# Pairwise-interaction tower on eight cores: smaller, contiguous weight transfers, earlier gathers and three filler matmuls

## The chip, the cores and the metric

The program runs on all 8 cores of one Trainium2 chip, cores 0 to 3 on one die and 4 to 7 on the other. Each core does the same work on its own 128 of the 1024 batch rows and reads the whole set of weights from memory; the cores exchange nothing. The metric is the device time of the slowest core in microseconds (us).

## The reference

40 embedding tables are read by index, which gives `x` of 128 rows x 40 fields x 128 numbers on each core. For each of the 780 pairs of fields there is a 128x128 matrix, and the pair's result is one number per row:

```
p = x[:, row, :]                              # row < col, 780 pairs
q = x[:, col, :]
z = jnp.einsum('bnd,end,bne->bn', p, kernel, q)
h = jnp.concatenate([z, dense_ctx], axis=1)   # 780 + 16 columns
h = jnp.maximum(h @ W_top1 + b_top1, 0.0)     # 796 -> 512
h = jnp.maximum(h @ W_top2 + b_top2, 0.0)     # 512 -> 256
y = h @ W_top3                                # 256 -> 1
```

All is in float32. The 780 matrices are 51 MB of the 56 MB that each core reads.

## The kernel before

**Units.** Four pairs make a unit: 195 units, 128 x 512 numbers of weights each (256 KB). Pairs are ordered so that field j is first needed late when j is high: unit 0 needs fields 1 to 3, field 12 comes with unit 16, field 16 with unit 30, field 18 with unit 38.

**TensorE (PE)** multiplies the transposed field q by the unit's weights into one of six PSUM banks (line 504, function `unit`). 32 of the units are "split units" (`SPLIT_UNITS`: 30, 38, 46, ... 86, then every fourth from 94): weights and field are cut into a high and a low part and multiplied in three cheaper matmuls (lines 500 to 502). Between units PE transposes fields as they arrive (line 453, in `fill_misc`) and, late, blocks of `h` (line 460) that feed the first layer (line 475). A transposition is placed `X_LEADS` units ahead of the field's first use; each waits for the field's gather and for the drain of the transposition ahead of it.

**VectorE (DVE)** and **ScalarE (ACT)** multiply a finished bank by p and sum it (lines 400, 407; 381). PE may reuse a bank when its sums are done. ACT also copies the transposed fields out of PSUM (line 367, semaphore `x_ready`).

**GpSimd (POOL)** runs one list in order, sorted by a due unit: the gathers of the 40 fields (line 320), the high and low parts of the weights of a split unit (lines 342 and 344, which wait for the load that holds the unit), and the high and low parts of the fields that split units use (lines 328 and 331). Gathers from field 12 on are due every `GATHER_EVERY` units, and some wait for a weight load (`GATHERS_AFTER`).

**SyncE (SP)** issues the weight loads in order (line 292): 8 loads of 2 units, 22 of 8 units, 3 of 1, held in `k_raw` with room for 48 units. A load is issued when the one two places ahead has landed (`IN_FLIGHT` = 2), so SP stands at each load till then. Behind load 9 and every third one follow the small operands and the first layer's weights.

**The end.** Behind unit 194 PE does the first layer's block 5, waits for the last sums, transposes the last block of `h` (28 rows), waits for ACT's copy, does the first layer's last block, waits for DVE, then the second layer (line 531) and the third (line 538).

## Time and profile before

| | us |
|---|---|
| three runs: median | 209.25 |
| three runs: fastest, slowest | 209.04, 235.24 |
| the profiled execution's own time | 210.21 |
| its span on the slowest core (core 0) | 208.2 |
| spans of the eight cores | 202.0 to 208.2 |
| PE, DVE, ACT, POOL busy on core 0 | 186.8, 161.2, 141.9, 111.8 |

The time of the profiled execution is 2.0 us more than the span of its slowest core. The eight cores run the same instructions on data of the same shape, so the difference between a core of 202.0 us and one of 208.2 us in the same execution shows what waits cost. A timeline row reads: start, duration, engine, line, operation, what it writes from what; in brackets the idle time of the engine ahead of it and what ended that. Rows of the timeline merge instructions of one kind (x10), and the end of a matmul is modelled, so a start is the firmer number. The clock column of a window (PEclk) is 1.00 at 2.4 GHz and 0.50 at 1.2 GHz.

### The profile page before, as it was taken

To read this page: it belongs to the slowest core of one execution; us is meant where nothing else is said; L and a number is where in the kernel's file an instruction comes from. 1 tells how busy PE (TensorE), PEld (TensorE's weight loads), DVE (VectorE), ACT (ScalarE), POOL (GpSimd) and SP (SyncE) were. 2 spreads that over 40 slices of the span, in tenths; PEclk is the share of its full clock that TensorE was granted. 3 is DMA by queue.
4 is the path that set the end of the run, shared out by engine and by line. 5 is a ranking of instruction groups with operands and counts; after the bars stand their busy time and mean duration, and the time that the engine had idled before them with its cause. 6 is when DMAs were issued, how large, how long until landed. Compare 5 with 4: busy or idle time off the path is not lost.

```text
span 208.2 us, 3312 instructions; the slowest of 8 cores (202.0 to 208.2 us)
## 1 busy us (share of the span) xinstructions
PE 186.8 (90%) x606; PEld 102.6 (49%) x606; DVE 161.2 (77%) x776; ACT 141.9 (68%) x937; POOL 111.8 (54%) x133
## 2 busy tenths in 40 slices
PE   0159856999999999999999999999999999999976
PEld 0044413545345554555455555565645555555564
DVE  0008941699875999988999989998899998899951
ACT  2012360597884888977896979959888988788800
POOL 4773460073773888784857765297733696600000
PEclk9999995899999999999999999999999999999987
DMA  5899899999999999999999999999999999410000
GB/s 69 226 250 257 201 291 312 312 323 302 343 323 342 323 324 341 326 312 353 321 331 334 346 331 360 316 324 335 318 346 348 334 344 327 177 52 3 0 0 0
DMA packets 8065, 56.13 MB, mean 270 GB/s; under 512 B 1872, under 2 KB 2385, under 8 KB 5230
## 3 DMA queue, kind: packets, MB, share of 16 engines
q1 hardware_dynamic: 6766, 53.31, 78.4%
q0 software_dynamic: 1280, 2.62, 4.8%
q8 instruction: 5, 0.08, 0.2%
q14 instruction: 14, 0.11, 0.1%
HBM read 55.93 MB, written 0.00 MB: 269 GB/s over the span
## 4 chain that ended last, share of the span: by engine, by line
PE 79%; DMA 13%; issue 3%; ACT 3%; DVE 2%; SPq 0%; DVEq 0%
PE psum L504 60%; DMA k_raw<-kernels 8%; DMA x<-tbl,idx 5%; PE psum L502 4%; PE psum L501 4%; PE psum L500 4%; PE psum L475 3%; ACT psum L381 2%; PE psum L531 2%; PE psum L453 2%; DVE psum L407 1%; PE psum L460 1%; PE psum L467 1%; SPq L292 0%; PE psum L538 0%
## 5 line engine op out<-in xcount | busy, mean ns | idle before, releaser
L504 PE MATMUL psum<-k_raw,xT 128*128 128x512 f32 (+3 forms) x368 | 153.7, 557 | 0.0
L381 ACT ACTIVATE psum<-psum 128x128 f32<-128x128 f32 x452 | 118.4, 262 | 35.3 <-DVE psum L400 34.3
L407 DVE SCALAR_TENSOR_TENSOR psum<-psum,x 128x128 f32<-128x128 f32 x328 | 85.1, 325 | 35.0 <-PE psum L504 16.6
L504 PEld LDWEIGHTS psum<-k_raw,xT 128*128 128x128 f32 x368 | 66.9, 197 | 54.3 <-issue 45.5
L381 ACT ACTIVATION_READ_ACCUMULATOR psum<-psum 128x1 f32 x452 | 84.1, 186 | 0.0
L400 DVE TENSOR_TENSOR psum<-psum,x 128x512 f32<-128x512 f32 x113 | 79.7, 716 | 5.1 <-PE psum L504 4.1
L320 POOL DMA_INDIRECT x<-tbl,idx x40 | 38.5, 962 | 16.0 <-issue 7.8
L407 DVE DVE_READ_ACCUMULATOR psum<-psum,x 128x1 f32 x328 | 46.5, 142 | 0.0
L344 POOL TENSOR_TENSOR k_low<-k_raw,k_high 128x512 fp32r<-128x512 f32 x32 | 40.8, 1275 | 2.6
L342 POOL CAST k_high<-k_raw 128x512 fp32r<-128x512 f32 x32 | 19.6, 611 | 27.7 <-DMA k_raw<-kernels 27.4
L453 PE MATMUL psum<-ident,x 128*128 128x128 f32 x39 | 9.5, 304 | 17.5 <-DMA x<-tbl,idx 16.8
L500 PE MATMUL psum<-k_high,xT_high 128*128 128x512 f32 (+2 forms) x36 | 24.9, 691 | 0.1
L367 ACT ACTIVATE xT<-psum 128x128 f32<-128x128 f32 (+2 forms) x25 | 8.1, 325 | 20.1 <-PE psum L453 17.8
L453 PEld LDWEIGHTS psum<-ident,x 128*128 128x128 f32 x39 | 5.6, 149 | 25.5 <-issue 22.5
L328 POOL CAST xT_high<-xT 128x128 fp32r<-128x128 f32 (+2 forms) x11 | 4.6, 416 | 22.3 <-ACT xT L367 21.8
L502 PE MATMUL psum<-k_high,xT_low 128*128 128x512 f32 (+2 forms) x36 | 13.5, 375 | 0.0
L501 PE MATMUL psum<-k_low,xT_high 128*128 128x512 f32 (+2 forms) x36 | 13.4, 373 | 0.0
L500 PEld LDWEIGHTS psum<-k_high,xT_high 128*128 128x128 f32 x36 | 6.8, 190 | 8.1 <-issue 6.4
L501 PEld LDWEIGHTS psum<-k_low,xT_high 128*128 128x128 f32 x36 | 6.8, 190 | 6.7 <-issue 6.7
L331 POOL TENSOR_TENSOR xT_low<-xT,xT_high 128x128 fp32r<-128x128 f32 (+2 forms) x11 | 8.5, 777 | 0.9
L475 PEld LDWEIGHTS psum<-hT,w 128*128 128x128 f32 (+1 forms) x56 | 7.2, 191 | 2.9 <-issue 1.7
L475 PE MATMUL psum<-hT,w 128*128 128x128 f32 (+1 forms) x56 | 7.6, 278 | 0.4 <-ACT hT L373 0.4
(21 smaller groups left out, 25.7 us busy)
## 6 DMA issues: line engine op xcount, KB each, us to landing
k_raw<-kernels SPq DMA_DIRECT2D x22, 2048.0 KB, 13.6
k_raw<-kernels SPq DMA_DIRECT2D x8, 512.0 KB, 6.0
w<-W SPq DMA_DIRECT2D x6, 256.0 KB, 13.8
k_raw<-kernels SPq DMA_DIRECT2D x3, 256.0 KB, 3.2
x<-tbl,idx POOLq DMA_INDIRECT x40, 8.3
w<-W SPq DMA_DIRECT2D x1, 512.0 KB, 13.0
w<-W SPq DMA_DIRECT2D x1, 56.0 KB
idx<-ids SPq DMA_DIRECT2D x1, 20.0 KB, 2.2
```

Of the source, the lines that this page charges most:

```text
L320: nc.gpsimd.indirect_dma_start(x[:, f, :], None, tables[f], bass.IndirectOffsetOnAxis(ap=idx[:, f:f + 1].bitcast(U32), axis=0)).then_inc(g ...
L342: nc.gpsimd.tensor_copy(k_high[:, n % SPLITS, :], raw_cols(u)).then_inc(k_high_ready, 1)
L344: nc.gpsimd.tensor_tensor(k_low[:, n % SPLITS, :], raw_cols(u), k_high[:, n % SPLITS, :].bitcast(F32), ALU.subtract).then_inc(k_low_ready, 1)
L381: last = nc.scalar.activation(products, products, ACT.Copy, accum_out=h[:, DENSE + p:DENSE + p + 1])
L400: nc.vector.tensor_tensor(dots, dots, x[:, i:i + UNIT, :].rearrange("p n d -> p (n d)"), ALU.mult).then_inc(multiplied, 1)
L407: last = nc.vector.scalar_tensor_tensor(dots, dots, 1.0, x[:, i, :], ALU.mult, ALU.mult, accum_out=h[:, DENSE + p:DENSE + p + 1])
L453: last = nc.tensor.transpose(bank_cols(MISC_BANK, k * PART, (k + 1) * PART), x[:, f, :], ident[:, :])
L475: last = nc.tensor.matmul(bank_cols(H1_BANK, o * PART, (o + 1) * PART), w1[0:rows, q, o * PART:(o + 1) * PART], hT[0:rows, q % 2, :], star ...
L500: nc.tensor.matmul(out, xT_high[:, field_slot(j), :], high, start=True, stop=False)
L501: nc.tensor.matmul(out, xT_high[:, field_slot(j), :], low, start=False, stop=False)
L502: last = nc.tensor.matmul(out, xT_low[:, field_slot(j), :], high, start=False, stop=True)
L504: last = nc.tensor.matmul(out, xT[:, field_slot(j), :], raw_cols(u, start, stop), start=True, stop=True)
```

## The change

The weight loads are cut otherwise and laid out otherwise in memory: 14 loads of 2 units, 41 of 4 and 3 of 1 (58 in place of 33), and each load is one contiguous block of memory, partition after partition, where before each partition's piece lay 399,360 bytes from the next. The first three loads go one at a time; from then on a load waits for the one four places ahead, with at most 16 units under way. Fields 12 to 17 are gathered by twos behind loads 4, 6 and 8, and fields from 18 on wait for no load; in POOL's list a gather from field 12 on is due every 2 units in place of 3. Fields that are transposed by twos or fours are transposed 1 or 3 units earlier. The small operands go behind load 14. PE gets three filler matmuls on a tile of zeros, around the last transposition and the last block of the first layer; DVE writes the zeros at its start.

```diff
-LOAD_SIZES = [2] * 8 + [8] * ((UNITS - sum([2] * 8) - 3) // 8) + [1] * 3
+LOAD_SIZES = [2] * 14 + [4] * ((UNITS - sum([2] * 14) - 3) // 4) + [1] * 3
-IN_FLIGHT = 2
+FLIGHT_UNITS, FLIGHT_LOADS = 16, 4
+SINGLE_LOADS = 3
-GATHER_EVERY = 3
+GATHER_EVERY, GATHER_FREE = 2, 18
+IDLE_BANK = 3
-GATHERS_AFTER = (0, 0, 0, 0, 0, 0, 3, 3, 3, 3, 3, 2)
+GATHERS_AFTER = (0, 0, 0, 0, 2, 0, 2, 0, 2)
-SMALL_AT, W2_AT = 9, 25
-X_LEADS = {0: 1, 1: 3, 2: 4, 4: 6}
+SMALL_AT, W2_AT = 14, 44
+X_LEADS = {0: 1, 1: 3, 2: 5, 4: 9}
+def last_before(l):
+    first = l
+    while first and l >= SINGLE_LOADS and l - first + 1 < FLIGHT_LOADS and sum(LOAD_SIZES[first - 1:l + 1]) <= FLIGHT_UNITS:
+        first -= 1
+    return first - 1 if first else None
...
-                if l >= IN_FLIGHT:
-                    sp.wait_ge(k_loaded[l - IN_FLIGHT], 16)
-                sp.dma_start(raw_cols(u, 0, n * COLS),
-                             kernels[:, u * COLS:(u + n) * COLS]).then_inc(k_loaded[l], 16)
+                before = last_before(l)
+                if before is not None:
+                    sp.wait_ge(k_loaded[before], 16)
+                block = kernels[u * PART * COLS:(u + n) * PART * COLS].rearrange("(p c) -> p c", p=PART)
+                sp.dma_start(raw_cols(u, 0, n * COLS), block).then_inc(k_loaded[l], 16)
...
-                if l >= SMALL_AT and (l - SMALL_AT) % 3 == 0 and (l - SMALL_AT) // 3 < BLOCKS:
-                    load_w1((l - SMALL_AT) // 3)
+                if l >= SMALL_AT and (l - SMALL_AT) % 5 == 0 and (l - SMALL_AT) // 5 < BLOCKS:
+                    load_w1((l - SMALL_AT) // 5)
...
-                if c is not None and (f == GATHERS_FIRST or c > gather_after(f - 1)):
+                if c is not None and f < GATHER_FREE and (f == GATHERS_FIRST or c > gather_after(f - 1)):
...
+            nc.vector.memset(zeros[:, :], 0.0).then_inc(zeros_ready, 1)
...
+            def keep_busy(b, cols):
+                nc.tensor.matmul(bank_cols(b, 0, cols), zeros[:, 0:PART], zeros[:, 0:cols], start=True, stop=True)
...
+            pe.wait_ge(zeros_ready, 1)
+            keep_busy(MISC_BANK, COLS)
             fill_misc(len(MISC) - 1)
+            keep_busy(IDLE_BANK, PART)
             layer1(BLOCKS - 1)
+            keep_busy(IDLE_BANK, 2 * PART)
...
+    K = np.asarray(inputs["L0_rec_kernel"])[:, order, :].reshape(EMBED, UNITS, COLS)
+    kernels = give("kernels", np.concatenate([K[:, u:u + n, :].ravel() for u, n in LOADS]))
```

POOL, from its first gather to the high and low parts of field 18 (needed by split unit 38). `x<-tbl,idx` is a gather, `k_high` and `k_low` are the parts of a split unit's weights, `xT_high` and `xT_low` those of a field. Before:

```order
L320 DMA x<-tbl,idx 128x128 [waits ids_loaded]
L320 DMA x<-tbl,idx 128x128 x11
L320 DMA x<-tbl,idx 128x128 [waits k_loaded6]
L320 DMA x<-tbl,idx 128x128 x2
L320 DMA x<-tbl,idx 128x128 [waits k_loaded7]
L320 DMA x<-tbl,idx 128x128 x2
L342 CAST k_high<-k_raw 128x512 [waits k_loaded9]
L344 TENSOR_TENSOR k_low<-k_raw,k_high 128x512 [waits k_high_ready]
L320 DMA x<-tbl,idx 128x128 [waits k_loaded8]
L320 DMA x<-tbl,idx 128x128
L328 CAST xT_high<-xT 128x128 [waits x_ready]
L331 TENSOR_TENSOR xT_low<-xT,xT_high 128x128 [waits x_high_ready]
```

Now, the same stretch:

```order
L335 DMA x<-tbl,idx 128x128 [waits ids_loaded]
L335 DMA x<-tbl,idx 128x128 x11
L335 DMA x<-tbl,idx 128x128 [waits k_loaded4]
L335 DMA x<-tbl,idx 128x128
L335 DMA x<-tbl,idx 128x128 [waits k_loaded6]
L335 DMA x<-tbl,idx 128x128
L335 DMA x<-tbl,idx 128x128 [waits k_loaded8]
L335 DMA x<-tbl,idx 128x128 x4
L357 CAST k_high<-k_raw 128x512 [waits k_loaded14]
L359 TENSOR_TENSOR k_low<-k_raw,k_high 128x512 [waits k_high_ready]
L335 DMA x<-tbl,idx 128x128 x4
L343 CAST xT_high<-xT 128x128 [waits x_ready]
```

The gather of field 12 (the thirteenth) waited for load 6, the seventh weight load, and now waits for load 4, the fifth. Three gathers (fields 18 to 20) have moved ahead of the first split unit's weights, and between those weights and the parts of field 16 there stand four gathers in place of two. Load 14 now holds units 28 to 31, as load 9 held units 24 to 31. Up to the parts of field 18, POOL then has the parts of unit 38's weights (which wait for load 16, units 36 to 39), two gathers, field 17's parts, two gathers and field 18's parts.

SP, the first weight loads. Before:

```order
L292 DMA k_raw<-kernels 128x1024 x2
L292 DMA k_raw<-kernels 128x1024 [waits k_loaded0]
L292 DMA k_raw<-kernels 128x1024 [waits k_loaded1]
L292 DMA k_raw<-kernels 128x1024 [waits k_loaded2]
L292 DMA k_raw<-kernels 128x1024 [waits k_loaded3]
```

Now:

```order
L308 DMA k_raw<-kernels 128x1024
L308 DMA k_raw<-kernels 128x1024 [waits k_loaded0]
L308 DMA k_raw<-kernels 128x1024 [waits k_loaded1]
L308 DMA k_raw<-kernels 128x1024
L308 DMA k_raw<-kernels 128x1024 [waits k_loaded0]
L308 DMA k_raw<-kernels 128x1024 [waits k_loaded1]
L308 DMA k_raw<-kernels 128x1024 [waits k_loaded2]
```

Load 1 now waits for load 0, and load 2 for load 1; loads 2 to 5 then go out together, since what loads 3 to 5 wait for has landed by then.

## Rows read from the trace of the kernel before

**Rows 1.** Spans and mean clock of two of the eight cores.

```profile
core 0: 208.2 us, clock 0.975
...
core 4: 202.0 us, clock 1.000
```

**Rows 2.** Page, core 0: memory traffic in 40 slices of 5.2 us.

```profile
GB/s 69 226 250 257 201 291 312 312 323 302 343 323 342 323 324 341 326 312 353 321 331 334 346 331 360 316 324 335 318 346 348 334 344 327 177 52 3 0 0 0
```

**Rows 3.** Timeline of PE, core 0: start, duration, engine, line, operation [idle before].

```profile
33.20 0.45 PE L453 MATMUL psum<-ident,x 128*128 128x128 f32 x1 [4.55 <-DMA x<-tbl,idx]
...
38.32 0.27 PE L453 MATMUL psum<-ident,x 128*128 128x128 f32 x1
...
59.00 0.47 PE L500 MATMUL psum<-k_high,xT_high 128*128 128x512 f32 x1
...
198.10 1.05 PE L475 MATMUL psum<-hT,w 128*128 128x128 f32 x8
```

**Rows 4.** Timeline of POOL, core 0: two gathers and the first split unit.

```profile
17.18 0.94 POOL L320 DMA_INDIRECT x<-tbl,idx  x1 [0.30 <-issue]
23.20 0.94 POOL L320 DMA_INDIRECT x<-tbl,idx  x1 [5.08 <-DMA k_raw<-kernels]
...
42.19 0.61 POOL L342 CAST k_high<-k_raw 128x512 fp32r<-128x512 f32 x1 [11.79 <-DMA k_raw<-kernels]
```

**Rows 5.** Windows, core 0: busy of PE, PEld, DVE, ACT, POOL; PEclk, DMA share, GB/s.

```profile
31.20:38.00 6.80, 4.80 (x9) 2.68 (x10) 1.80 (x9) 0.43 (x2) 0.00 (x0) 0.50 0.96 304
...
201.90:205.30 3.40, 3.40 (x16) 3.40 (x16) 0.45 (x3) 0.00 (x0) 0.00 (x0) 0.50 0.00 0
```

**Rows 6.** Timeline of PE, core 4: fields 12 and 13, split units 30 and 38, block 5.

```profile
29.81 0.30 PE L453 MATMUL psum<-ident,x 128*128 128x128 f32 x1 [0.49 <-DMA x<-tbl,idx]
...
32.61 0.27 PE L453 MATMUL psum<-ident,x 128*128 128x128 f32 x1
...
45.38 0.47 PE L500 MATMUL psum<-k_high,xT_high 128*128 128x512 f32 x1
...
54.29 0.47 PE L500 MATMUL psum<-k_high,xT_high 128*128 128x512 f32 x1 [0.90 <-POOL xT_low L331]
...
193.38 1.05 PE L475 MATMUL psum<-hT,w 128*128 128x128 f32 x8
```

**Rows 7.** Timeline of PE, core 1: field 12.

```profile
30.64 0.33 PE L453 MATMUL psum<-ident,x 128*128 128x128 f32 x1
```

**Rows 8.** Windows, core 4: columns as in Rows 5.

```profile
5.00:10.00 5.00, 0.45 (x1) 0.18 (x1) 0.00 (x0) 0.00 (x0) 3.78 (x5) 1.00 0.93 242
60.00:100.00 40.00, 40.00 (x127) 21.08 (x126) 36.47 (x168) 32.26 (x216) 28.46 (x34) 1.00 0.99 327
```

**Rows 9.** Page, core 0, DMA issues: count, KB each, median us from issue to landing.

```profile
k_raw<-kernels SPq DMA_DIRECT2D x22, 2048.0 KB, 13.6
k_raw<-kernels SPq DMA_DIRECT2D x8, 512.0 KB, 6.0
...
idx<-ids SPq DMA_DIRECT2D x1, 20.0 KB, 2.2
```

**Rows 10.** Timeline of POOL, core 4: from split unit 30 to field 18's parts.

```profile
38.38 0.61 POOL L342 CAST k_high<-k_raw 128x512 fp32r<-128x512 f32 x1 [9.90 <-DMA k_raw<-kernels]
...
40.49 0.98 POOL L320 DMA_INDIRECT x<-tbl,idx  x1
...
53.19 0.31 POOL L328 CAST xT_high<-xT 128x128 fp32r<-128x128 f32 x1
53.58 0.45 POOL L331 TENSOR_TENSOR xT_low<-xT,xT_high 128x128 fp32r<-128x128 f32 x1
```

**Rows 11.** Timeline of PE, second layer on core 0.

```profile
201.90 3.65 PE L531 MATMUL psum<-l1T,w 128*128 128x128 f32 x16 [0.48 <-DVE l1T L422]
```

**Rows 12.** Timeline of PE, core 4: last transposition and second layer.

```profile
194.93 0.27 PE L460 MATMUL psum<-ident,h 128*28 128x128 f32 x1 [0.49 <-issue]
...
197.18 2.02 PE L531 MATMUL psum<-l1T,w 128*128 128x128 f32 x16 [0.47 <-DVE l1T L422]
```

More of the change, by code:

```diff
@@ L240, in tower @@
         ones = sb("ones", [1, PART])
+        zeros = sb("zeros", [PART, COLS])
         psum = ctx.enter_context(nc.psum_tensor("psum", [PART, 8 * COLS], F32))
@@ L250, in tower @@
         ident_ready = sem("ident_ready")
+        zeros_ready = sem("zeros_ready")
         misc_filled = sem("misc_filled")
@@ L567 @@
     tables = [give(f"tbl_{f}", inputs[f"tbl_{f}"]) for f in range(FIELDS)]
-    kernels = give("kernels", np.asarray(inputs["L0_rec_kernel"])[:, order, :].reshape(EMBED, PAIRS * EMBED))
+    K = np.asarray(inputs["L0_rec_kernel"])[:, order, :].reshape(EMBED, UNITS, COLS)
+    kernels = give("kernels", np.concatenate([K[:, u:u + n, :].ravel() for u, n in LOADS]))
     w1 = np.asarray(inputs["W_top1"])
```

## The prediction

> **What bounds the kernel now.** I read the cores first. Core 4 is done in 202.0 us at full clock, core 0 needs 208.2 [rows 1], though both run the same list. From split unit 38 to block 5, core 0 takes 198.10 - 59.00 = 139.10 us [rows 3] and core 4 193.38 - 54.29 = 139.09 us [rows 6]. So PE sets the pace there, the same on every core, and nothing that this change does to transfers behind unit 38 can shorten it. What differs lies ahead of unit 38 and behind block 5.
>
> Ahead: on core 0 PE stands idle 4.55 us till field 12 has been gathered [rows 3]. POOL issued that gather at 23.20, having waited 5.08 us for load 6 [rows 4], and it took 10.0 us to reach PE. In the idle time TensorE's clock fell to its lower level, 1.2 GHz, and stayed there from 31.2 to 38.0 [rows 5]; from field 12 to field 13 PE then needed 38.32 - 33.20 = 5.12 us. On core 4 the same wait is 0.49 us, the clock held, and the stretch takes 32.61 - 29.81 = 2.80 us [rows 6]. That is 4.06 + 2.32 = 6.4 us between the two cores. Core 4 gives 0.90 of it back at split unit 38, where it waits for POOL's parts of field 18 [rows 6].
>
> Behind: on core 0 the clock is low again from 201.9 to 205.3 [rows 5], and the second layer takes 3.65 us [rows 11] against 2.02 on core 4 [rows 12]: 1.6 us.
>
> Last the transfers. The memory traffic is 226 to 257 GB/s in the stretch of the 2-unit loads and above 300 for most of the rest [rows 2]; on core 4 it is 242 early and 327 late, with the DMA engines 0.93 and 0.99 busy [rows 8]. Of the small loads two were under way, 1 MB, and of the big ones 4 MB.
>
> **The change, part by part.** I take core 4 as the measure, since it shows the kernel nearly without the two cold stretches, and ask what a late core of that kind does.
>
> *Gather of field 12.* POOL's gathers follow each other at 0.94 + 0.30 us [rows 4], so field 11's, issued at 17.18, is followed by field 12's at 18.4, or when load 4 has landed, 19.5 at the latest by the rates below. Those 10.0 us of before had 2 MB loads beside them, these will not; with the 10.0 us it would reach PE at 28.4 to 29.5, and core 4 wants it at 29.81 - 0.49 = 29.3, core 0 at 33.20 - 4.55 = 28.65. The wait goes, with it the cold stretch: -6.9 us on core 0, -0.5 on core 4. Fields 14 to 17 are gathered later by one or two loads, and PE wants each about 2.7 us later than the one ahead (29.81 to 32.61 [rows 6]); they have room.
>
> *How late a core can be without that wait.* Core 1 reaches field 12 at 30.64 without idle time [rows 7], 0.83 behind core 4, from differences in the first gathers. **PE's own chain** for such a core puts unit 38 at 54.29 - 0.90 + 0.83 = 54.2.
>
> *The loads.* Load 0 goes alone at 1.2. Its time lies between 2.2 us (the 20 KB of indices) + 0.52 MB / 327 GB/s = 3.8 and the 6.0 us that a small load takes beside another [rows 8, 9]; I take 4.0, as little else is under way. Load 1 likewise: 9.2. Then loads 2 to 5 start. Up to the end of load 14 (unit 31) there are 28 units of 0.262 MB and 18 gathers of 0.066 MB to move, 8.5 MB, and 2.2 us of start and landing. At 242 GB/s, the row of the small loads, load 14 is there at 9.2 + 2.2 + 35.1 = 46.5; at 327, the row of a full queue, at 37.4. I take 327: four loads under way (2 MB, later 4 MB) resemble the stretch whose queue never ran dry, and of a small load's 6.0 us over a third is fixed time, as 2.2 us for 20 KB shows [rows 9]. Contiguity is priced at nothing; no row separates it.
>
> *POOL between load 14 and PE.* A split unit's weight parts take 40.49 - 38.38 = 2.1 us [rows 10], a gather 1.25, a field's parts 54.03 - 53.19 = 0.85 [rows 10]. Behind load 14 stand parts, four gathers, field 16's parts: 2.1 + 5.0 + 0.85 = 8.0 us, so unit 30 can start at 45.4, just as on core 4 (45.38 [rows 6]). Then unit 38's parts, two gathers, field 17, two gathers, field 18: 2.1 + 2.5 + 0.85 + 2.5 + 0.85 = 8.8 us. **POOL's chain** allows unit 38 at 37.4 + 16.8 = 54.2, as late as PE's own. Before, two gathers fewer stood in front of field 16, and on core 4 unit 38 waited all the same. So the earlier gathers are free only while load 14 comes by about 37.5; each us later costs a us.
>
> *The end.* The filler of 512 columns stands where PE idles 0.49 us [rows 12]. It is as long as a unit, at most 2.80 / 3 = 0.93 [rows 6], so it can delay the last transposition by 0.44; I take that, as the lower end is nothing. The two shorter ones (a quarter and a half of it) stand in gaps of about their length: nothing. In return the cold second layer goes: from the core that had it, 1.6 us.
>
> *At nothing:* the small operands behind load 14 (issued a few us later than before, first wanted between units 30 and 38), earlier transpositions of pairs and fours (the count is the same, their gathers come 10 us earlier), 25 more issues on SP (SP only waits between them), the zeros on DVE (it has no dots yet).
>
> **Sum**, for the slowest core: 54.2 + 139.1 + (202.0 - 193.38 = 8.6) + 0.4 = 202.3 us of span; with the 2.0 that the profiled execution has beside its span, **204.3 us**. That execution took 210.21, 1.0 above the median of 209.25, which I set the forecast against: -2.4%. About 2% is what a measurement of this kernel tells from no change.
>
> **A rule that speaks against the change.** On the rows, small loads moved 242 GB/s and big ones 327 [rows 8]. The Trainium skill, "DMA: Bandwidth & Descriptors", section Bandwidth, says to batch transfers to at least 1 MiB for 75% of peak or more; all 14 loads ahead of unit 28 are of half that. The trace agrees as far as these two rows go, though in them the bytes under way differ as well as the size. By that rule the stretch would stay at the lower rate, and the time would be that of the second rival below.
>
> **Rivals.**
>
> 1. *The weights come at a rate in between.* At 285 GB/s, half way, load 14 lands at 41.2, unit 38 starts at 58.0 by POOL's chain, and the time is 208.1: no change. For it: 8 cores read at once, and core 0 had 201 GB/s in one early slice [rows 2]. Against it: two small loads under way left gaps that four fill.
> 2. *The weights stay at the rate of the small loads, and POOL's list makes it worse.* At 242, load 14 lands at 46.5, unit 30 at 54.5 and unit 38 at 63.3: 213.4, slower by 2%; a PE idle that long would also run cold, as on core 0 (+2.3): 215.7. It decides from load 14 at 46.5 on. For it: DMA engines 0.93 busy at that rate [rows 8], which leaves little to fill. Against it: the same engines moved 327 at 0.99, so a good part of that busy time must have been waiting.
> 3. *PE gets ahead.* Quiet memory in the first 9 us brings fields 1 to 4 earlier, by 1 to 2 us, with weights at 340 GB/s (load 14 at 36.4, or 35.4 if the first two loads take 3.5 us each): 203.3 to 202.3. For it: PE stands idle for gathers to begin with. Against it: POOL issues gathers at its own pace, one in 1.25 us.
> 4. *The change doesn't do what it says:* load 4 lands later than 23 us, so that field 12 is gathered no earlier, or the clock falls at the end all the same (+1.6). That leaves 206 to 209. Against it: loads 2 to 4 and six gathers are 2.0 MB, and even at 242 GB/s load 4 lands at 9.2 + 2.2 + 8.1 = 19.5.
>
> **How the numbers follow.** Forecast 0.55, its own range 202.8 to 206.0 (load 14 one us earlier to two later), about a fifth of it above 205.1; rival 1 0.22; rival 2 0.07; rival 3 0.12; rival 4 0.04. Faster by over 2% (below 205.1): 0.43 + 0.12 = 0.55. Within 2%: 0.12 + 0.22 + 0.04 = 0.38. Slower: 0.07. The range leaves out rival 2, the upper part of rival 1 and the lower end of rival 3: 202.5 to 209.3.
>
> **What would show it.** Right: no idle of PE over 1 us between fields 9 and 18, no clock of 0.50 between unit 1 and the end, field 12 issued near 18.4, split unit 30 near 45 and unit 38 near 54, traffic above 300 GB/s from 10 us on, 139 us from unit 38 to block 5. Wrong: POOL waiting for load 14 beyond 38, PE waiting for `xT_low` or `k_low` at unit 30; a second layer of over 3 us; a time over 139 us behind unit 38, by which the smaller loads would have held PE up in the middle.

## The result and the profile after

The changed kernel takes 213.2 us (median of its four runs, 211.58, 213.09, 213.31 and 237.37) against 209.2 before: ratio 1.0168, 95% interval 1.0096 to 1.0241. Forecast were 204.3, with 202.5 to 209.3. The profiled execution took 213.31, of which 211.3 are the span of its slowest core, core 7. (Every ratio here leaves disturbed runs out, here 237.37 and with h1 213.47 and 214.62 among them, and five of the kernels below had too few others for a ratio, so that single times stand for them, in e2 of runs in which one die was late throughout.)

Spans and mean clock of four cores of the changed kernel:

```profile
core 0: 202.6 us, clock 1.000
core 1: 207.6 us, clock 0.991
...
core 6: 208.0 us, clock 0.992
core 7: 211.3 us, clock 0.984
```

Core 0, the late core of before [rows 1], is done at 202.6, within 0.3 of my sum. Core 1 is 5 us behind it, core 7 another 3.7. First core 7: the timeline of PE, at fields 9, 10 and 11, split unit 38, block 5 and the second layer.

```profile
23.04 0.27 PE L469 MATMUL psum<-ident,x 128*128 128x128 f32 x1
...
27.50 0.33 PE L469 MATMUL psum<-ident,x 128*128 128x128 f32 x1 [2.46 <-issue]
...
35.49 0.48 PE L469 MATMUL psum<-ident,x 128*128 128x128 f32 x1 [4.52 <-ACT xT L382]
...
63.36 0.47 PE L516 MATMUL psum<-k_high,xT_high 128*128 128x512 f32 x1 [0.21 <-issue]
...
202.45 1.05 PE L491 MATMUL psum<-hT,w 128*128 128x128 f32 x8
...
206.46 2.02 PE L557 MATMUL psum<-l1T,w 128*128 128x128 f32 x16
```

From unit 38 to block 5 it is 202.45 - 63.36 = 139.09 us, as before [rows 3, 6]; the loss lies ahead. PE stands idle twice, not for a gather but for ACT's copies of transposed fields. ACT and DVE on the same core:

```profile
27.17 0.28 ACT L382 ACTIVATE xT<-psum 128x128 f32<-128x128 f32 x1 [5.39 <-remote]
34.06 0.26 ACT L396 ACTIVATE psum<-psum 128x128 f32<-128x128 f32 x1 [6.62 <-DVE psum L415]
```

```profile
24.14 0.08 DVE L422 DVE_READ_ACCUMULATOR psum<-psum,x 128x1 f32 x1 [1.17 <-issue]
...
32.33 0.30 DVE L422 SCALAR_TENSOR_TENSOR psum<-psum,x 128x128 f32<-128x128 f32 x1 [4.37 <-PE psum L520]
```

PE transposed field 9 at 23.04; ACT had nothing else to do and copied it at 27.17, 3.9 us after the transposition's end. The releaser is given as "remote": the profile finds no instruction that ended near the release, though in the kernel only PE's transpositions raise the semaphore that ACT waits for here. So the release itself came late. DVE's read of its own accumulator, else right behind the product, came 1.17 us late. So several engines at once get or pass on their work late. I call this a **hold-up**. Windows of core 7 in that stretch (columns as in [rows 5]):

```profile
23.00:40.00 17.00, 10.03 (x23) 4.10 (x23) 7.19 (x41) 3.38 (x22) 6.82 (x8) 0.80 0.98 314
```

The transfers went on at 314 GB/s, so it isn't the memory that stands. Nor is it code loading: from 22 to 27.9 us the core's queues carry weights (q1) and gathers (q0) alone, and ACT goes on at 27.17 without a packet of instructions. (Columns: packets, MB, share of the 16 engines.)

```profile
q1 hardware_dynamic: 408, 1.49, 79.4%
q0 software_dynamic: 123, 0.25, 16.9%
```

Behind the idle time PE's clock is lower (0.80 on the mean of the window). 2.46 + 4.52 of idle and the units at the lower clock behind it make up the 9.2 us by which unit 38 is behind the 54.2 of my sum.

Now core 1: POOL from load 14 on (the four rows are unit 30's first part, the first and the last of four gathers, and field 16's second part; the fifth waits for load 16), and PE at split units 30 and 38.

```profile
42.27 0.61 POOL L357 CAST k_high<-k_raw 128x512 fp32r<-128x512 f32 x1 [7.14 <-DMA k_raw<-kernels]
...
44.39 0.98 POOL L335 DMA_INDIRECT x<-tbl,idx  x1
...
48.06 0.94 POOL L335 DMA_INDIRECT x<-tbl,idx  x1 [0.27 <-issue]
...
49.39 0.45 POOL L346 TENSOR_TENSOR xT_low<-xT,xT_high 128x128 fp32r<-128x128 f32 x1
50.58 0.61 POOL L357 CAST k_high<-k_raw 128x512 fp32r<-128x512 f32 x1 [0.74 <-DMA k_raw<-kernels]
```

```profile
50.10 0.47 PE L516 MATMUL psum<-k_high,xT_high 128*128 128x512 f32 x1 [4.78 <-POOL xT_low L346]
...
59.66 0.47 PE L516 MATMUL psum<-k_high,xT_high 128*128 128x512 f32 x1
```

That is the chain which the prediction worked out, 42.27 to 50.10 = 7.8 us, only that load 14 landed at 42.2 here and not at 37.4. It landed at 37.4 to 38.4 on cores 0, 3, 4 and 7 and at 40.8 to 42.7 on 1, 2, 5 and 6 (the time at which SP issues load 18, which waits for it). Memory traffic on the page of core 7, in 40 slices of 5.3 us:

```profile
GB/s 111 164 349 302 302 324 318 323 329 344 348 316 352 310 337 332 332 330 340 352 347 343 342 345 337 345 291 349 332 343 330 347 288 67 2 2 0 3 0 0
```

Over 300 from the third slice on (but for 291 in one), where before it was 201 to 257 for three slices [rows 2]; but in the first two slices no more bytes than before, since one load at a time was under way. The cores do not get the same. Cores 6 and 7 from 10.6 to 37 us:

```profile
10.60:37.00 26.40, 20.60 (x63) 10.56 (x63) 15.67 (x94) 9.67 (x58) 14.14 (x15) 1.00 0.89 271
10.60:37.00 26.40, 17.26 (x41) 8.41 (x42) 10.04 (x66) 4.67 (x25) 14.14 (x15) 0.89 0.99 319
```

Core 7 moves 319 GB/s with its DMA engines busy throughout (0.99), core 6 271 at 0.89. Of the others 0, 3 and 4 move 316 to 324, and 1, 2 and 5 283 to 288. The difference lies ahead of 26 us, where cores 0, 3, 4 and 7 move 316 to 323 GB/s and cores 1, 2, 5 and 6 225 to 256; from 26 to 37 us all eight move 308 to 338. Core 6:

```profile
10.60:26.00 15.40, 10.24 (x33) 5.82 (x34) 6.84 (x51) 2.25 (x8) 7.54 (x8) 1.00 0.83 225
26.00:37.00 11.00, 10.36 (x31) 4.75 (x29) 8.83 (x44) 7.42 (x50) 6.60 (x7) 1.00 0.98 336
```

### The profile page after: what moved, and what is told of

Same layout as the page of the kernel before. It is cut to its first block, busy times and chain, and to the rows that moved or that the text cites. A ratio compares the mean times of both kernels' runs of the same rounds, so it can differ in the third digit from the quotient of the medians.

```text
span 211.3 us, 3391 instructions; the slowest of 8 cores (202.6 to 211.3 us)
## 1 busy us (share of the span) xinstructions
PE 189.2 (90%) x612; PEld 101.9 (48%) x612; DVE 162.2 (77%) x777; ACT 141.9 (67%) x937; POOL 111.2 (53%) x133
## 4 chain that ended last, share of the span: by engine, by line
PE 88%; DMA 4%; issue 3%; POOL 2%; DVE 1%; ACT 1%; DVEq 0%
PE psum L520 69%; PE psum L516 4%; PE psum L518 4%; PE psum L517 4%; PE psum L491 3%; DMA x<-tbl,idx 3%; PE psum L469 2%; POOL x L335 2%; DMA idx<-ids 1%; PE psum L557 1%; PE psum L526 1%; ACT psum L396 1%; DVE psum L422 1%; PE psum L483 1%; PE psum L476 0%
## 5 line engine op out<-in xcount | busy, mean ns | idle before, releaser
L520 PE MATMUL psum<-k_raw,xT 128*128 128x512 f32 (+3 forms) x368 | 156.0, 562 | 0.0
L520 PEld LDWEIGHTS psum<-k_raw,xT 128*128 128x128 f32 x368 | 66.8, 197 | 53.9 <-issue 44.8
L335 POOL DMA_INDIRECT x<-tbl,idx x40 | 38.2, 955 | 13.7 <-issue 9.9
L469 PE MATMUL psum<-ident,x 128*128 128x128 f32 x39 | 10.0, 311 | 18.8 <-DMA x<-tbl,idx 11.5
L343 POOL CAST xT_high<-xT 128x128 fp32r<-128x128 f32 (+2 forms) x11 | 4.6, 421 | 39.4 <-ACT xT L382 39.4
```

Source lines behind the costliest of these rows:

```text
L335: nc.gpsimd.indirect_dma_start(x[:, f, :], None, tables[f], bass.IndirectOffsetOnAxis(ap=idx[:, f:f + 1].bitcast(U32), axis=0)).then_inc(g ...
L469: last = nc.tensor.transpose(bank_cols(MISC_BANK, k * PART, (k + 1) * PART), x[:, f, :], ident[:, :])
L520: last = nc.tensor.matmul(out, xT[:, field_slot(j), :], raw_cols(u, start, stop), start=True, stop=True)
```

## The experiments

Two theories run through the experiments. A: load 14 comes late on half of the cores, and POOL's list behind it costs the time. H: many gathers in a row without a pause bring the hold-ups.

In the table, "held up" counts cores of the one profiled execution with an idle time of ACT, DVE or PE of over 2 us that ends in "remote"; "unit 31" is when the load with that unit lands, lowest to highest of the eight cores; "unit 38" when PE starts it. b kernels are edits of the kernel before, the others of the changed one.

| kernel | edit in words | ratio to before, 95% interval | held up | unit 31, us | unit 38, us |
|---|---|---|---|---|---|
| before | | 1 | 1 | 38.3-42.2 | 54.3-59.0 |
| after | the change | 1.0168 [1.0096, 1.0241] | 2 | 37.4-42.7 | 54.7-63.4 |
| e1 | all gathers ahead of load 14's wait | 1.0232 [1.0166, 1.0298] | 4 | 38.3-42.2 | 55.5-62.5 |
| e2 | no one-at-a-time start | (215.65, 216.88 us) | 4 | 35.6-37.9 | 53.9-66.2 |
| e3 | two 2-unit loads under way | (216.39 us) | 1 | 43.1-47.8 | 62.0-66.6 |
| e4 | weights strided as before | 1.0142 [1.0083, 1.0201] | 0 | 39.4-43.8 | 57.6-62.3 |
| e5 | eight 2-unit loads under way | 1.0105 [1.0024, 1.0186] | 0 | 38.5-42.7 | 55.6-59.9 |
| e6 | all gathers as before | 0.9895 [0.9851, 0.9939] | 2 | 37.2-41.7 | 54.5-57.4 |
| e7 | only fields 18 on as before | 0.9955 [0.9904, 1.0006] | 1 | 36.6-41.3 | 54.0-57.5 |
| e8 | only fields 12 to 17 as before | (211.98, 212.15 us) | 1 | 37.6-42.3 | 54.5-62.0 |
| h1 | change's list, with pauses | 0.9986 [0.9956, 1.0016] | 1 | 37.7-43.0 | 54.8-61.7 |
| c1 | e6, parts of 30 and 38 late | 1.0114 [1.0044, 1.0184] | 1 | 37.3-41.7 | 55.4-62.7 |
| c2 | c1 with pauses | 0.9939 [0.9909, 0.9969] | 0 | 37.3-42.4 | 54.4-58.4 |
| c3 | e6 with pauses | 0.9892 [0.9843, 0.9940] | 1 | 35.9-41.3 | 53.7-57.0 |
| c4 | c3, eight loads under way | 0.9924 [0.9864, 0.9983] | 0 | 37.4-41.9 | 53.3-57.5 |
| c5 | c3, no one-at-a-time start | none | 0 | 34.1-35.4 | 57.1-61.3 |
| b1 | fields 12, 13 behind load 4 | 1.0107 [1.0025, 1.0190] | 4 | 38.5-43.5 | 54.3-59.5 |
| b2 | fillers alone | 0.9929 [0.9887, 0.9971] | 1 | 38.6-42.4 | 53.8-58.1 |
| b3 | fields 12 to 17 without a wait | (211.74, 212.31 us) | 4 | 38.6-42.8 | 55.2-61.1 |
| b4 | old loads with fillers, pauses | 0.9993 [0.9906, 1.0080] | 1 | 40.6-43.4 | 54.6-58.4 |

### First theories: POOL's list behind load 14, or the depth of the queue

**e1, fields 21 to 24 gathered ahead of load 14's wait**

```diff
-[(u - SPLIT_LEAD, 2, n) for n, u in enumerate(SPLIT_UNITS)]
+[(u - SPLIT_LEAD if n else first_parts(), 2 if n else 0.5, n) for n, u in enumerate(SPLIT_UNITS)]
```

(`first_parts()` is the place of field 16's parts.)

> The changed kernel with POOL's list in another order: fields 21 to 24 are gathered before POOL waits for load 14, so that between load 14 and field 16's parts only unit 30's own parts are left. Theory A (load 14 comes late on cores 1, 2, 5 and 6, and POOL's list behind it costs the time): behind load 14 stand 2.1 + 0.85 = 3.0 us instead of 8.0, unit 30 starts near 46 on every core that was not held up earlier, and those four cores go from 205.1 - 208.0 us of span to 202.5 - 204.5. If A were all, the time would be 205 to 206.5. Theory B (the slowest core is one on which all engines stand still for some us between 22 and 32, as on core 7): such a core is still there and sets the time, 209 to 213, whatever POOL's order is.

No better: 1.0232. Where no core is held up unit 30 starts at 44.7 to 47.6, as theory A said, but all four cores of one die (4 to 7) have hold-ups, 41 us into the run too, and on cores 0 and 3 the wait moved to unit 38 (3.8 and 4.2 us for field 18's parts, behind load 16). Shortening POOL's list bought nothing.

**e3 and e5, the depth of the queue**

```diff
-l - first + 1 < FLIGHT_LOADS
+l - first + 1 < (2 if l < 14 else FLIGHT_LOADS)
```

> The changed kernel with two of the 2-unit loads under way instead of four (loads 0 to 2 still one at a time, the 4-unit loads as they are). Theory B1 (the deeper queue of weights is what holds whole cores up, ACT and DVE instructions coming late without a releaser): no core is held up, or one at most as before the change, and fields 5 to 7 land up to 2 us earlier. Theory B2 (hold-ups come by chance, at any depth): one to three cores have one, as in the changed kernel. Theory A (load 14 and POOL's list): load 14 lands at the rate of two small loads, 242 to 285 GB/s from 9.2 us on, at 41 to 46.5 on every core; unit 30 starts 8 us behind it, 49 to 54.5, and the time is 208 to 213 even without any hold-up.

```diff
-FLIGHT_UNITS, FLIGHT_LOADS = 16, 4
+FLIGHT_UNITS, FLIGHT_LOADS = 16, 8
```

> The changed kernel with up to eight of the 2-unit loads under way (16 units, the cap on units unchanged, loads 0 to 2 still one at a time). Theory B1 (depth of the weight queue holds cores up): hold-ups of all engines on four cores or more, or longer than the 5.4 us of core 7, and fields 5 to 7 land 1 to 2 us later than with four; time 213 to 217. Theory B2 (chance): as many as with four, one to three cores; time 210 to 214. Load 14 lands no earlier than with four if the rate of 300 to 320 GB/s is what 8 cores get, and at 36 or earlier if depth still buys rate.

B1 falls: with eight loads under way no core is held up, and the time is no higher than with four (1.0105 against 1.0168, intervals that overlap). With two, load 14 comes at 43 to 48 and unit 38 at 62 or later: that is my rival 2 in full. Of two, four and eight under way, four are enough; eight bring load 14 no earlier.

**b1, the earlier gather of field 12 alone**

```diff
-GATHERS_AFTER = (0, 0, 0, 0, 0, 0, 3, 3, 3, 3, 3, 2)
+GATHERS_AFTER = (0, 0, 0, 0, 2, 0, 2, 2, 3, 3, 3, 3)
```

> The kernel before, with its own loads and list, but fields 12 and 13 gathered behind load 4, 14 and 15 behind load 6, 16 and 17 behind load 7. My step on the gather of field 12: the 4.55 us of idle time and the cold stretch of 2.32 go on core 0. Unit 30 is then held by load 9 and POOL's list (load 9 at 42.2 on core 0 plus 2.1 + 2.5 + 0.85 gives 47.6 against 49 to 50), so that of the 6.9 us some 2 to 3 are left: spans of 203 to 206, time 206 to 207.5. Rival: POOL's list and the loads set unit 30 on the slowest core already, and the time stays at 208.5 to 209.5. Second rival: the earlier gathers take as much from the loads as they give: 209 to 210.

A little slower than before, which no theory had. Two things replace the wait for field 12. Cores 0 and 2 wait 4.5 and 3.2 us for load 8, eight units in one piece, which lands there at 36.4 and 36.0; PE of core 0:

```profile
36.47 5.23 PE L504 MATMUL psum<-k_raw,xT 128*128 128x512 f32 x6 [4.47 <-issue]
```

and all four cores of one die are held up, 3 to 5.5 us.

### The parts of the change apart

**e2, no one-at-a-time start:** `SINGLE_LOADS = 3` becomes 0.

> The changed kernel without the one-at-a-time start: up to four loads under way from the first one on. Theory A1 (load 14 is late because only 0.5 MB of weights move in the first 9 to 10 us; the later rate of about 300 GB/s only makes up for it): traffic is at 300 GB/s from about 5 us on, load 14 lands at 34 to 37 on every core instead of 37.4 to 42.7, unit 30 is then set by PE at 45 to 47, unit 38 at 54 to 56, spans 202.5 to 204.5, time 204.5 to 207. Theory A2 (the gathers of the first fields and the weights share one rate, so what one gains the other loses): fields 0 to 6 land 2 to 4 us later, PE's first unit starts at 13 to 15 instead of 11.5, unit 38 at 57 to 59, time 208 to 211. Theory B2 (held-up cores by chance): one to four cores of one die stand still for some us between 18 and 42 us whatever the loads do, which adds 0 to 4 us to either.

A1 is right on the loads: unit 31 lands at 35.6 to 37.9, and cores 4 and 5 start unit 38 at 55.2 and 53.9. But cores 0 to 3 have the longest hold-ups of all, as this row of ACT on core 0 shows, and start it at 64 to 66.

```profile
27.56 0.28 ACT L382 ACTIVATE xT<-psum 128x128 f32<-128x128 f32 x1 [6.86 <-remote]
```

**e4, weights strided:** the source is `kernels[:, u * COLS:(u + n) * COLS]` again.

> The changed kernel with the weights laid out as before (each load takes 128 rows of one large matrix, a row 0.4 MB behind the other) instead of one contiguous block for each load. I priced contiguity at nothing: load 14 at 37 to 43, the same rate of 300 to 320 GB/s, time 211 to 214. Rival: contiguous blocks are what brought the rate up from 250 to 300 GB/s; then the early rate falls to 250 to 270 and load 14 lands 3 to 6 us later, time 214 to 218. Second rival: contiguous blocks crowd the memory (8 cores read the same block at about the same time), and the strided ones are faster by 1 to 3 us.

The time is that of the changed kernel within the intervals; load 14 lands 1.8 us later on the mean of eight cores (41.6 against 39.8), in one profile each. Contiguity is worth nothing that these runs resolve. No core is held up in this profile, and the time is that of the change all the same: on core 0 load 14 lands at 43.7, PE waits 4.4 us for POOL's parts at unit 30, which it starts at 51.7, and unit 38 follows at 62.3. So theory A alone can take a core as far as 210 us.

**e6, the old gathers under the new loads and fillers**

```diff
-GATHER_EVERY, GATHER_FREE = 2, 18
+GATHER_EVERY, GATHER_FREE = 3, FIELDS
-GATHERS_AFTER = (0, 0, 0, 0, 2, 0, 2, 0, 2)
+GATHERS_AFTER = (0, 0, 0, 0, 0, 0, 3, 3, 0, 0, 0, 3, 0, 0, 3, 0, 3, 0, 3, 0, 3, 0, 2)
```

> The changed kernel with the gathers of before: fields 12 to 17 by threes behind loads 6 and 7, the later ones every third unit and behind the same units as before. Theory A (the earlier gathers stand in POOL's list behind load 14): two gathers fewer, 2.5 us, between load 14 and unit 30, but field 12 is gathered only behind load 6 (20 to 27 us in the changed kernel), PE waits 1 to 6 us for it, and the cold stretch is back; time 210 to 214, no better than the changed kernel. Rival: the gathers as moved cost more than they give, and with the old ones the new loads give 205 to 208.

The rival won: 0.9895, faster than before and 2.7% below the change (0.9895 / 1.0168 = 0.973). The new gathers cost what the rest gives, and more. Field 12 does not make PE wait here either. POOL and PE of core 1, the core with the latest load 14 of this run:

```profile
25.73 0.94 POOL L335 DMA_INDIRECT x<-tbl,idx  x1 [7.86 <-DMA k_raw<-kernels]
...
41.73 0.61 POOL L357 CAST k_high<-k_raw 128x512 fp32r<-128x512 f32 x1 [9.00 <-DMA k_raw<-kernels]
...
50.09 0.61 POOL L357 CAST k_high<-k_raw 128x512 fp32r<-128x512 f32 x1 [1.95 <-DMA k_raw<-kernels]
```

```profile
32.07 0.27 PE L469 MATMUL psum<-ident,x 128*128 128x128 f32 x1
...
48.40 0.47 PE L516 MATMUL psum<-k_high,xT_high 128*128 128x512 f32 x1
...
57.44 0.47 PE L516 MATMUL psum<-k_high,xT_high 128*128 128x512 f32 x1 [1.05 <-POOL xT_low L346]
```

Field 12's gather goes out at 25.73, later than before, and PE has it by 32.07 without waiting: at most 6.3 us, against the 10.0 beside 2 MB loads [rows 3, 4]. Load 14 is nearly as late as on core 1 above (41.73), but unit 30 follows in 6.7 us without idle time.

**b2, the zeros and the three fillers alone**

> The kernel before with nothing but the zeros and the three filler matmuls at the end. My step: the filler of 512 columns can cost up to 0.44 us on every core, the cold second layer (3.65 us against 2.02) goes on the cores that have it, so the time goes from 209.1 to 207.5 - 209.5. Rival: the second layer is cold on few of the slowest cores, and the fillers give nothing or cost 0.4: 209 to 209.6.

0.9929, which of 209.2 is 1.5 us: the tail's step holds.

### Which gathers, and what about them

**e7 and e8, the two halves of the gather change**

```diff
 e7:
-GATHER_EVERY, GATHER_FREE = 2, 18
+GATHER_EVERY, GATHER_FREE = 3, FIELDS
-GATHERS_AFTER = (0, 0, 0, 0, 2, 0, 2, 0, 2)
+GATHERS_AFTER = (0, 0, 0, 0, 2, 0, 2, 0, 2, 0, 0, 3, 0, 0, 3, 0, 3, 0, 3, 0, 3, 0, 2)
 e8:
-GATHERS_AFTER = (0, 0, 0, 0, 2, 0, 2, 0, 2)
+GATHERS_AFTER = (0, 0, 0, 0, 0, 0, 3, 3, 2)
```

> The changed kernel with fields 12 to 17 gathered early, by twos behind loads 4, 6 and 8, as the change has them, but fields 18 and on every third unit and behind the same loads as before (two gathers fewer between load 14 and unit 30, one fewer between load 16 and unit 38). Theory A (it is the gathers in POOL's list behind the loads that cost): as with all the old gathers, unit 30 at 47 to 49, unit 38 at 55 to 57.5, time 206.5 to 209. Theory H (a stream of gathers without a pause is what holds the cores of one die up: ACT and DVE instructions that come 2 to 7 us late, their releaser given as remote): the early fields are what matters, hold-ups on two to four cores, time 210 to 213 as in the changed kernel.

> The other half: fields 12 to 17 by threes behind loads 6 and 7 as before, and the later ones as the change has them (every second unit, none waiting for a load from 18 on). Theory A: four gathers behind load 14 and four behind load 16 in POOL's list, unit 30 at load 14 + 8.0 = 46 to 50, unit 38 at load 16 + 8.8 = 55 to 60, time 209 to 211.5. Theory H: POOL pauses at load 6, few hold-ups, time 206.5 to 208.5 as with all the old gathers.

It is the later fields: with them as before 0.9955, with them moved 212. That looks like theory A. But in e8 POOL issues fields 12 to 20 in a row, nine gathers, and cores 5, 6 and 7 stand 3.5 to 4.8 us for ACT's copies at 35 to 39 us, ahead of load 14. So H was not out.

**b3, eighteen gathers in a row:** in the kernel before, only fields from 18 on wait for loads (`if c is not None and f >= 18 and ...`).

> The kernel before, but fields 12 to 17 gathered without waiting for any load: POOL issues 18 gathers in a row, one in 1.25 us, from 3.5 to 26 us. Theory H (the stream of gathers without a pause holds the cores of one die up): hold-ups on four cores of one die, 3 to 8 us each, the time 212 to 216. Rival (chance): the core that waited for field 12 gains, and loads 6 to 8 come up to 1 us later; hold-ups on one core or none, time 207.5 to 210, and PE waits for load 8 (units 16 to 23) instead of field 12, as it did for 4.5 us with fields 12 and 13 behind load 4.

As H said: four cores of one die, 212. ACT and PE on core 6:

```profile
19.71 0.28 ACT L367 ACTIVATE xT<-psum 128x128 f32<-128x128 f32 x1 [1.54 <-PE psum L453]
26.75 0.28 ACT L367 ACTIVATE xT<-psum 128x128 f32<-128x128 f32 x1 [6.76 <-remote]
```

```profile
20.04 0.33 PE L453 MATMUL psum<-ident,x 128*128 128x128 f32 x1 [0.35 <-issue]
...
27.08 0.48 PE L453 MATMUL psum<-ident,x 128*128 128x128 f32 x1 [4.96 <-ACT xT L367]
```

The transposition is done at 20.4, its copy comes at 26.75.

**c1, e6 with the parts of units 30 and 38 late:** both are placed right ahead of the parts of the last field that they need.

> The changed kernel with the gathers of before, and in addition the weight parts of units 30 and 38 moved down POOL's list to right ahead of the field parts that these units need, so that the gathers of fields 18 to 22 are issued while POOL would wait for loads 14 and 16. Theory A: behind load 14 stand 3.0 us instead of 5.5, behind load 16 again 3.0 instead of 7.6; unit 30 is set by PE at 46 to 48, unit 38 by PE at 54 to 56, time 205 to 207 against 207.5. Theory H or any other in which POOL's list does not matter: no change, 207 to 208.5. Against it: the five gathers (0.33 MB) move ahead of loads 15 and 16 and may make these 1 us later.

Theory A alone falls here: the list behind the loads is shorter, and the time goes from 0.9895 to 1.0114. On cores 5 and 7 fields 12 to 19 now go in a row, and PE waits 3.2 us for ACT's copy on both. (On cores 1 and 2, on the other die, the same eight go in a row without such a wait.) PE on core 7:

```profile
37.48 0.47 PE L470 MATMUL psum<-ident,x 128*128 128x128 f32 x1 [3.17 <-ACT xT L383]
```

### The test: pauses alone

**h1, the change's list with pauses**

```diff
-GATHER_EVERY, GATHER_FREE = 2, 18
+GATHER_EVERY, GATHER_FREE = 2, 21
-GATHERS_AFTER = (0, 0, 0, 0, 2, 0, 2, 0, 2)
+GATHERS_AFTER = (0, 0, 0, 0, 0, 1, 1, 1, 1, 1, 1, 1, 1, 1, 2)
```

> The changed kernel with its own list on POOL, every gather at its place, but fields 12 to 20 wait for one load each (12 for load 5, 13 for load 6, ... 20 for load 13), which land 1.5 to 2.5 us apart; the change lets 12 and 13 go behind load 4, 14 and 15 behind 6, 16 to 20 behind 8. Theory H (many gathers in a row hold the cores of one die up): no idle time of ACT or DVE with the releaser remote over 2 us on more than one core, unit 30 still at load 14 + 8.0 (46 to 50.5), unit 38 at 55 to 60, time 209 to 210.5 against 213.2. Theory A (it is the list behind loads 14 and 16 alone): the list is the same, so the time stays at 211.5 to 213.5. If later gathers of fields 12 and 13 make PE wait on cores with late loads, up to 1 us more.

0.9986 against 1.0168, no instruction at another place. The profiled execution is the one of 214.62 us; POOL and PE of core 7, the core with the latest load 14:

```profile
23.18 0.94 POOL L335 DMA_INDIRECT x<-tbl,idx  x1 [5.97 <-DMA k_raw<-kernels]
24.78 0.94 POOL L335 DMA_INDIRECT x<-tbl,idx  x1 [0.66 <-DMA k_raw<-kernels]
26.50 0.94 POOL L335 DMA_INDIRECT x<-tbl,idx  x1 [0.78 <-DMA k_raw<-kernels]
...
43.08 0.61 POOL L357 CAST k_high<-k_raw 128x512 fp32r<-128x512 f32 x1 [3.26 <-DMA k_raw<-kernels]
```

```profile
43.36 0.27 PE L469 MATMUL psum<-ident,x 128*128 128x128 f32 x1
...
50.90 0.76 PE L516 MATMUL psum<-k_high,xT_high 128*128 128x512 f32 x1 [4.66 <-POOL xT_low L346]
```

On this core the fields follow each other without such a wait, and what is left is theory A, 50.90 - 43.08 = 7.8 us. Over all eight cores one hold-up is left, 2.6 us on core 3, and that core sets this execution's time with a span of 212.6: there PE waits 3.2 and 2.6 us for POOL's parts at units 30 and 38 and then runs at 0.50 from 61.2 to 71.4. With this execution and that of 213.47 h1 has a mean of 210.4, against 212.7 for the change: 2.3 us, where the ratios give 3.8. So the pauses help, and theory A makes long executions by itself.

**c3 and c2, the old later gathers with pauses, and with late parts**

```diff
 c3 (against e6):
+GATHERS_AFTER = (0, 0, 0, 0, 0, 1, 1, 1, 1, 1, 1, 1, 1, 0, 3, 0, 3, 0, 3, 0, 3, 0, 2)
 c2: the same, with the late parts of c1
```

> The changed kernel with the later gathers (from field 18 on) of the kernel before, and fields 12 to 17 waiting for one load each, 5 to 10. Theory H: no hold-up, unit 30 at 46 to 48.5, unit 38 at 54.5 to 57.5, time 206.5 to 208, at least as good as the 0.9895 of the kernel with all the old gathers. Without H: between that kernel and the one with fields 12 to 17 by twos, 0.990 to 0.996, 207.5 to 208.8.

> The same as the kernel before it in this list (old later gathers, fields 12 to 17 one behind each of loads 5 to 10), and the weight parts of units 30 and 38 right ahead of the field parts that these units need, so that fields 18 and 19 are gathered behind loads 11 and 12, ahead of load 14. With fields 12 to 19 in a row this order of the list took 213.0 us (1.0114). Theory H: with the pauses the hold-ups at 35 to 38 us are gone, and behind load 14 stand only 3.0 us: unit 30 at 46 to 48, unit 38 at 54.5 to 57, time 206 to 207.5. Theory that gathers ahead of load 14 cost by the bandwidth they take, or by the place in the list: no better than 211 to 213.

c2 goes from c1's 1.0114 to 0.9939 by the pauses alone, as H asked, and the two intervals do not overlap. Load 14 lands as in c1 (37.3 to 42.4 against 37.3 to 41.7), so it isn't that the gathers without pauses took the rate from the loads. It isn't the best, since unit 38's parts now stand behind field 18's transposition and PE waits 1.4 us for field 18's parts on every core. c3 gives 0.9892. It differs from h1 in the later gathers only, and 0.9892 / 0.9986 = 0.991 is therefore what POOL's list behind loads 14 and 16 costs; their intervals do not overlap.

**b4, c5 and c4, the loads by themselves**

```diff
 b4 (b2 with other waits):
-GATHERS_AFTER = (0, 0, 0, 0, 0, 0, 3, 3, 3, 3, 3, 2)
+GATHERS_AFTER = (0, 0, 0, 0, 0, 1, 2, 3, 3, 3, 3, 2)
 c5 (c3 with SINGLE_LOADS = 0):
+GATHERS_AFTER = (0, 0, 0, 0, 0, 0, 0, 0, 0, 0, 1, 1, 1, 3, 5, 0, 3, 0, 3, 0, 3, 0, 2)
 c4 (c3):
+FLIGHT_UNITS, FLIGHT_LOADS = 16, 8
```

> The kernel before with its own loads (eight of 2 units, then 8 units each, two under way), the three fillers, and field 12 gathered behind load 5, 13 and 14 behind load 6, 15 to 17 behind load 7. If the new loads give nothing: the same 0.989 as with the new loads and paced gathers, 207 to 208.5. If they give what the 2-unit loads and the depth promise: PE waits here for load 8 (units 16 to 23, landing at 32 to 36.5) for 1 to 4.5 us on the late cores, and the time is 208 to 209.5 (0.993 to 1.0).

> The best kernel so far (new loads, old later gathers, fillers) without the one-at-a-time start, and the pauses of POOL moved to where the loads then land: 12 behind load 10, 13 behind 11, 14 behind 12, 15 to 17 behind 13. Theory H: POOL pauses from 17.5 to 21 us, so the hold-ups of 5 to 7 us on four cores are gone or down to one core; fields 0 to 3 land 2 to 3 us later, load 14 at 35 to 38, unit 38 at 54 to 57, time 206 to 208.5. Theory that the start itself (three loads more in the first 9 us beside the first gathers) makes the hold-ups: four cores of one die with 3 to 7 us, time 212 to 216.

> The best kernel so far with up to eight 2-unit loads under way instead of four. With the gathers of the change that step gave 210.65 against 213.2, which H puts down to the pauses it makes (load 8 is known to have landed only at 30 to 34). With paced gathers H expects little: load 14 at 38 to 42 as with four, fields 12 to 17 later by 2 to 5 us because loads 5 to 10 are reported later, so PE waits for field 12 by 0 to 4 us; time 207 to 210.

In b4 PE waits for load 8 on the late cores, here core 6, and no gain over the kernel before is left that its two times resolve:

```profile
35.14 5.27 PE L508 MATMUL psum<-k_raw,xT 128*128 128x512 f32 x6 [2.78 <-DMA k_raw<-kernels]
```

By c3 against b4 the new loads are worth about 1% once the gathers are paced (0.9892 against 0.9993), by e6 against b2, both with the old gathers, 0.3% (0.9895 against 0.9929). Both times the intervals overlap, so what the new loads are worth stays open. In the profile of c5 no core is held up although nothing starts one at a time, so the start alone doesn't bring the hold-ups; unit 31 lands at 34.1 to 35.4. I had put the pause too late: PE waits 1.7 to 4.2 us for field 12 on cores 0 to 5, whose spans are 205.0 to 207.8, and whether an earlier pause would beat c3 wasn't tried. c4 is no different from c3.

**Best of all:** e6 and c3, 1.1% below the kernel before.

## Why the prediction was wrong

- **139.1 us from unit 38 to block 5, 9.0 behind it.** Right: 139.09 and 211.3 - 202.45 = 8.9 on core 7. The smaller loads hold nothing up in the middle.
- **The tail.** Right: the second layer takes 2.02 on core 7, and the fillers alone gave 0.9929.
- **Field 12's wait goes.** Right on PE, wrong in its cause. With the old gather it goes as well (e6), since the gather lands 6.0 to 7.2 us behind its issue on cores 4 to 7 of e6, where before it took 8.1 to 9.1 on the same cores and 10.0 to PE on core 0. And alone, on the old loads, the earlier gather made the kernel slower (b1): behind that wait stood load 8, which I had not asked for. The change has 2-unit loads there. Another wait came that I had no term for: PE stands 1.1 to 2.4 us for field 5, 6 or 7 on every core of the changed kernel. The gathers of fields 6 to 11 land 6.7 to 8.2 us behind their issue beside four small loads (cores 0 to 3), where before, beside two, they took 3.5 to 5.8 (cores 4 to 7). It takes back what the quiet start gives: the first transposition comes at 6.8 to 8.0 instead of 8.6 to 9.8, as rival 3 had it, and field 12 is transposed hardly earlier than on the early cores of before (29.4 at best, against 29.6).
- **The rate.** Nearly right on cores 0, 3, 4 and 7, 316 to 324 GB/s from 10.6 to 37 us, too high for the others with 271 to 288. Rival 2 as I had it falls. With it falls what I drew from a rule: the Trainium skill, "DMA: Bandwidth & Descriptors", section Bandwidth, asks for 1 MiB and more, and here 0.5 MB loads, four under way, move 319 on core 7, near the 327 of 2 MB ones [rows 8]. With two under way load 14 is as late as rival 2 had it (e3, 43.1 to 47.8).
- **Load 14 at 37.4 on every core: the first step that failed.** It landed at 37.4 to 42.7, 39.8 on the mean. Load 0 took 4.2 to 5.3 us and load 1 3.5 to 4.6, where I had 4.0 each; that is up to 1.9 us. The rest is the rate on cores 1, 2, 5 and 6. I had written that each later microsecond costs one, and it did (core 6: load 14 5.3 later, unit 38 at 60.1, 5.9 later). By this alone the time is 208.0 + 2.0 = 210.0, that is rival 1 with a somewhat later load. One core's rate, taken for eight, was the mistake.
- **The earlier gathers "have room" and are "free only while load 14 comes by about 37.5": the second step that failed, and the one that makes the kernel slower than before.** I looked whether they would be in time, and whether they were in POOL's way, and not at what eight to fourteen gathers in a row do to the other engines. In the profile it takes core 7 to 211.3, 3.3 us beyond core 6. Pauses alone are worth 0.9986 / 1.0168 = 0.982 by the ratios, that is 3.8 us, and 2.3 with h1's two long executions. The trace of before had such a hold-up on one core (ACT idle 3.26 us at 20.38 on core 3, "remote", 12 gathers in a row behind it); I didn't look at that core.
- **Slower at all.** My rival for it was load 14 at 46.5. It came from elsewhere: no load 14 was later than 42.7. That 213.2 lies next to the 213.4 of that rival is chance.

Put together, from the ratios: the rest of the change -1.1% (c3), POOL's longer list behind loads 14 and 16 +0.9% (from c3 to h1), gathers without pauses +1.8% (from h1 to the change). The steps lead from one kernel to the next, so it is no check that they add up to the measured +1.7.

## What to carry to other kernels

That gathers are in time and the queue is idle doesn't make it free to move them ahead: their pace counts, and a wait that paces them may be worth more than the wait costs. A wait of PE that is taken away uncovers what arrives next (here load 8), so read when that lands before the gain is booked. And take arrival times from all cores: the slowest of eight sets the time, and a resource shared by them is not the same on each.

## What the runs showed of the hardware that I had not expected

**Hold-ups, on one die at a time.** Over the 20 profiles 29 cores have an idle time of over 2 us that ends in "remote", all in the first 45 us. In each profile all of them are on one die, and it is the die on which the trace lacks part of the landings: of the 16 that each gather of fields 5 to 17 has, all are recorded on the four cores of the other die (but for one gather on four cores), and fewer than 16 for 7 to 13 of these gathers on each core of this one. On that die 17 of 23 cores on which POOL issued 14 or more gathers without a pause of 1 us were held up, and 12 of 57 with fewer. On the other die 23 cores issued 14 or more in a row as well, and none of its 80 cores was held up. So gathers in a row are not enough by themselves; something that differs from die to die in an execution has to come with them. The changed kernel shows both cases within one die. POOL on core 7 goes on to field 12 without a pause, on core 6 it waits for load 4 first:

```profile
17.92 0.94 POOL L335 DMA_INDIRECT x<-tbl,idx  x1 [0.27 <-issue]
```

```profile
22.62 0.94 POOL L335 DMA_INDIRECT x<-tbl,idx  x1 [4.58 <-DMA k_raw<-kernels]
```

Cores 7 and 4 (18.15, no pause) are held up, 6 and 5 (pause of 3.31) are not. That hold-ups are rarer with pauses is shown by these counts, and that the time falls with pauses by c2 against c1 and h1 against the change; why gathers in a row bring hold-ups is not shown. That missing records and late engines share a die would fit a hold-up in the path of the records, which is a guess: the Trainium skill, "NOTIFIC — the notification-queue block", section "Overflow: three behaviours, one of which stalls the engine", says that the block's inner pipeline holds its producers back rather than lose a record inside. No run here shows that block, nor what an execution that records nothing would take.

**One core of each pair of neighbours gets its weights first.** In the changed kernel load 14 lands at 38.2 and 42.2 on cores 0 and 1, 40.9 and 38.1 on 2 and 3, 37.4 and 40.8 on 4 and 5, 42.7 and 38.4 on 6 and 7; in e1 the pairs are 1.7 to 3.9 apart, and in three of them the other core leads. So a core's place doesn't settle which one it is.
